# First attention: the context is turned by transposing DMAs instead of by TensorE, and split one batch ahead

## The chip, the core and the metric

The kernel runs on one core of one Trainium2 chip. The metric is the device time of one execution in microseconds (us), lower is better. TensorE multiplies matrices, VectorE (DVE) and ScalarE (ACT) work element by element, GpSimd (POOL) does little here, SyncE (SP) only issues transfers. SP and ACT have a DMA queue each; each engine carries out its own instructions in order.

## The reference

Four layers on x [4, 256, 512]; only the first is changed. Its features are a context of 1601 rows per batch:

```python
Q = jnp.einsum('btx,dx->btd', text, Wq) + bq          # text = layernorm(x)
K = jnp.einsum('bpx,dx->bpd', features, Wk) + bk
attn = softmax(jnp.einsum('btd,bpd->btp', Q, K) / sqrt(512))
x = x + jnp.einsum('btp,bpd->btd', attn, features)
x = x + ternary_ffn(layernorm(x), w_up, w_down)
x = x + xattn(layernorm(x), ctx, Wq1, Wk1, Wv1, Wo1)  # 32 heads, keys and values from the same context
x = x + lora_ffn(x)
```

## The kernel before

Every operand of a big product is split into two fp16 halves, high and low, and `mm3` makes three matmuls of each product. The context of a batch is 13 tiles of 128 rows (the last has 65).

`prepare` loads the weights (SP's queue), splits them, multiplies Wq by Wk into M (`m_split`), and makes the layer norm's statistics. `load_context` has loaded the first batch's context by then.

`attention0` loops over 4 batches. In a batch, in TensorE's order:

1. The layer-normed tokens (`xln`) are turned (8 fp32 transposes).
2. **Turning the context**: for each of the 13 tiles ACT rounds it to fp16 (`natural_hi`), DVE takes the rest (`nat`, low half), TensorE turns both halves with 4 transposes each into PSUM, DVE copies the turned high half to `ctx_T` and ACT the low one.
3. Keys of the second attention's head 0 (`keys(b, 0)`), queries of the first attention (`xT` by M), keys of head 1, scores, keys of heads 2 and 3, with softmax and the turned probabilities between them. Keys go out to DRAM (`k_scr`) from SP's queue.
4. `attend(b, 0)`, the first 128 tokens' weighted context (pv 0), then **the values' products**: 13 tiles of 12 matmuls, each result split by ACT and DVE into `v_stage`, with the second 128 tokens' probabilities turned among the first four tiles; then `attend(b, 1)` (pv 1).

Beside it runs a stream of 16 weight pieces per batch (`wp_raw`, 256 KB each) for the later layer: ACT's queue loads piece i+1 and stores piece i-1 while ACT and DVE split piece i. One such step follows each of the 13 value tiles, and ACT waits there for the piece's load (L421) ahead of the next value tile. SP also loads pieces of the feed-forward weights (`fp_raw`, four pairs per batch, L351 and L352), each after DVE has summed the pair before (`magnitudes`, L556); the third pair is summed after value tile 5. The staged values go to `v_scr` (L366) in two parts of four stores.

Two PSUM banks serve keys, queries, pv and values in turn (`p_order`), so TensorE may run one result ahead of ACT and DVE. The second attention already uses transposing DMAs from SP's queue, of 15 blocks of 128 columns each:

```python
sp.dma_start_transpose(pT[:, h % 2, 0:KT1, q * 128:(q + 1) * 128], hl[:, q, 0, :]).then_inc(t_done[q], 16)  # L1167
```

Of the kernel before, what the change touches and what calls it, by code (L numbers as in the profile page):

```python
# [50 lines left out]
CUT0 = banks(NC)  # L51

# [26 lines left out]
def layer_norm_stats(nc, dve, chain, K, stats, s_var, s_pow, moments):  # L79
# [5 lines left out]
    chain(last)  # L85
# [17 lines left out]
def build(nc, x, ctx4, Wq0, bq0, Wk0, bk0, Wup, Wdn, Wq1, Wk1, Wv1, Wo1, baseW, gateW, loraA, loraB, out):  # L103
# [5 lines left out]
    with ExitStack() as keep:  # L109
# [14 lines left out]
        with ExitStack() as a:  # L124
# [6 lines left out]
                "loaded": a.enter_context(nc.semaphore("ctx_loaded")),  # L131
# [8 lines left out]

def load_context(sp, M, ctx4, b):
    sp.dma_start(M["ctx"][:, 0:KT0 - 1, :],
                 ctx4[bass.ds(b, 1), 0:(KT0 - 1) * 128, :].rearrange("a (t p) d -> p (a t) d", p=128)
                 ).then_inc(M["loaded"], 16)
    sp.dma_start(M["ctx"][0:REST, KT0 - 1, :],
                 ctx4[bass.ds(b, 1), (KT0 - 1) * 128:NC, :].rearrange("a p d -> p (a d)")
                 ).then_inc(M["loaded"], 16)


def prepare(nc, ps, K, M, x, ctx4, Wq0, bq0, Wk0, bk0, Wk1, Wv1):  # L150

    with ExitStack() as c:
# [14 lines left out]
        block = c.enter_context(nc.Block())  # L167

        @block.sync
        def _(sp):  # L170
            for i, w in enumerate((Wq0, Wk0, Wk1, Wv1)):
                if i == 2:
                    sp.dma_start(K["x"][:, :, :], x.rearrange("b (q p) d -> p (b q) d", p=128)).then_inc(s_xin, 16)
                sp.dma_start(raw[:, i], w.rearrange("(c p) n -> p c n", p=128)).then_inc(s_w[i], 16)

            load_context(sp, M, ctx4, 0)
            sp.wait_ge(s_xin, 16)

        @block.gpsimd
        def _(pool):  # L180
            nc.gpsimd.memset(K["id32"][:, :], 0.0).then_inc(s_id, 1)
            nc.gpsimd.memset(K["id16"][:, :], 0.0).then_inc(s_id, 1)
            nc.gpsimd.memset(K["mhalf"][:, :], -0.5).then_inc(s_id, 1)
            pool.wait_ge(s_id, 3)
            for m in (K["id32"], K["id16"]):
                nc.gpsimd.affine_select(out=m[:, :], in_=m[:, :], compare_op=ALU.not_equal, fill=1.0, base=0,
                                        pattern=[[-1, 128]], channel_multiplier=1).then_inc(s_id, 1)

            pool.wait_ge(s_var, 1)
            nc.gpsimd.tensor_tensor(M["stats"][2][:, 0, :], M["stats"][1][:, :], K["mhalf"][:, :], ALU.pow).then_inc(s_pow, 1)  # L190

        @block.scalar
        def _(act):
# [3 lines left out]
            for i, dst in enumerate((spl[:, 0, 0], spl[:, 1, 0], K["wk"][:, 0], K["wv"][:, 0])):  # L197
                act.wait_ge(s_w[i], 16)
                nc.scalar.activation(dst, raw[:, i], ACT.Copy, scale=SW).then_inc(s_hi, 1)
            for i in range(DC):  # L200
                act.wait_ge(s_m, i + 1)
                nc.scalar.activation(M["m"][:, 0, i, :], ps[:, i, :], ACT.Copy, scale=1.0 / SW).then_inc(s_mh, 1)

        @block.vector
        def _(dve):

            for i, (hi, lo) in enumerate(((spl[:, 0, 0], spl[:, 0, 1]), (spl[:, 1, 0], spl[:, 1, 1]),
                                          (K["wk"][:, 0], K["wk"][:, 1]), (K["wv"][:, 0], K["wv"][:, 1]))):
                if i == 2:
                    dve.wait_ge(s_xin, 16)  # L210
                    layer_norm_stats(nc, dve, Chain(dve, s_ch), K, M["stats"], s_var, s_pow, range(NT))
# [3 lines left out]
                                               ALU.mult, ALU.subtract).then_inc(s_lo, 1)  # L215
            for i in range(DC):
# [12 lines left out]
            nc.vector.tensor_tensor(M["wb"][:, 1, :], wb32[:, :], M["wb"][:, 0, :], ALU.subtract)  # L229

# [21 lines left out]

def attention0(nc, ps, K, M, ctx4, Wq1, Wo1, Wup, Wdn, k_scr, v_scr, wq_scr, wo_scr):


    with ExitStack() as c:
# [6 lines left out]
        raw = M["ctx"]  # L263
        nat = sb("ctx_nat", [128, 2, KT0, D], fp16)
        ctT = sb("ctx_T", [128, 2, DC, NCP], fp16)
# [22 lines left out]
        p_order = [("k", 0, j) for j in range(4)] + [("q", i) for i in range(DC)] + [("c", 0)]  # L288
        p_order += [("k", h, j) for h in (1, 2, 3) for j in range(4)] + [("pv", 0)]
        p_order += [("v", kt) for kt in range(KT0)] + [("pv", 1)]  # L290
# [11 lines left out]
        ctx_loaded, nat_hi, nat_lo = M["loaded"], sem("nat_hi"), sem("nat_lo")  # L302
        f_loaded, f_clamped, f_summed = sem("f_loaded"), sem("f_clamped"), sem("f_summed")

        c_ready, c_free = [sem(f"c_ready{s}") for s in range(2)], [sem(f"c_free{s}") for s in range(2)]
# [17 lines left out]
        def rows(kt):  # L323
            return 128 if kt < KT0 - 1 else REST
# [22 lines left out]
        def _(sp):  # L347
            def ffn_pieces(n):

                sp.wait_ge(f_summed, 2 * n + 2)  # L350
                sp.dma_start(fraw[:, 0, :], Wup[bass.ds(n * 128, 128), :]).then_inc(f_loaded, 16)  # L351
                sp.dma_start(fraw[:, 1, :], Wdn.rearrange("h (q n) -> (h q) n", n=512)[bass.ds(n * 128, 128), :]  # L352
                             ).then_inc(f_loaded, 16)

            def stores(b):
                for h in range(KVH):

                    sp.wait_ge(k_staged, b * KVH + h + 1)
                    sp.dma_start(k_scr[bass.ds(b, 1), h].rearrange("a p n -> p (a n)"),
                                 kst[:, h % 2].rearrange("p s n -> p (s n)")).then_inc(k_stored[h % 2], 16)  # L360
                    ffn_pieces(b * KVH + h)
                for k, (t0, t1) in enumerate(VPARTS):

                    sp.wait_ge(v_staged, b * 2 + k + 1)
                    for h in range(KVH):
                        sp.dma_start(v_scr[bass.ds(b, 1), h, :, t0 * 2 * HD:t1 * 2 * HD].rearrange("a p n -> p (a n)"),  # L366
                                     vst[:, h, t0:t1].rearrange("p t s n -> p (t s n)")).then_inc(v_stored, 16)


            sp.sem_inc(f_summed, 2)  # L370
            with sp.Fori(0, NB - 1) as b:

                sp.wait_ge(nat_lo, (b + 1) * KT0)
                load_context(sp, M, ctx4, b + 1)
                stores(b)
            stores(NB - 1)

# [13 lines left out]
        def _(act):  # L391
# [8 lines left out]

            def natural_hi(kt):
                nc.scalar.activation(nat[0:rows(kt), 0, kt, :], raw[0:rows(kt), kt, :], ACT.Copy,
                                     scale=SX).then_inc(nat_hi, 1)
# [53 lines left out]
            with act.Fori(0, NB) as b:  # L457
                load_piece(b, 0)
                act.wait_ge(ctx_loaded, (b + 1) * 32)
                natural_hi(0)  # L460
                for kt in range(KT0):
                    if kt + 1 < KT0:
                        natural_hi(kt + 1)

                    act.wait_ge(c_ready[1], b * KT0 + kt + 1)
                    nc.scalar.activation(ctT[:, 1, :, kt * 128:kt * 128 + rows(kt)],
                                         ps[:, 2 + kt % 2, 0:256].bitcast(fp16).rearrange("p (c n) -> p c n", c=DC)
                                         [:, :, 0:rows(kt)], ACT.Copy).then_inc(c_free[1], 1)
# [6 lines left out]
                keys_hi(b, 0)  # L475
                for i in range(DC):

                    n = pj["q", i]
                    act.wait_ge(p_ready, p_at(b, "q", i))
                    nc.scalar.activation(q32[:, i, :], pbank(n)[:, 0:NTOK], ACT.Identity, bias=M["qb"][:, i:i + 1],  # L480
                                         scale=SQ / math.sqrt(D) / (SX * SW)).then_inc(p_free[n % 2], 1)
                for i in range(DC):

                    n = pj["q", i]
                    act.wait_ge(p_free[n % 2], b * (PJ // 2) + n // 2 + 2)
                    nc.scalar.activation(qT[:, 0, i, :], q32[:, i, :], ACT.Copy).then_inc(q_hi, 1)
                keys_hi(b, 1)
# [4 lines left out]
                keys_and_exps(b, 3, 1)  # L492
                weights_hi(b, 2)

                act.wait_ge(v_stored, 32 * KVH * (b + 1))
                for kt in range(KT0):
# [4 lines left out]
                    if kt < NG:  # L501
                        probs_hi(b, 1, (kt,))
# [3 lines left out]
                act.wait_ge(p_ready, p_at(b, "pv", 1))  # L506

        @block.vector
        def _(dve):
# [56 lines left out]
            def attended(b, q):  # L566
# [5 lines left out]
                if q < QT - 1:  # L572

                    dve.wait_ge(p_free[n % 2], b * (PJ // 2) + n // 2 + 2)
                    row_moments(nc, K, b * QT + q)

            with dve.Fori(0, NB) as b:
                chain = Chain(dve, chain_s, b * CH)
# [6 lines left out]
                for kt in range(KT0):  # L585

                    r = rows(kt)
                    dve.wait_ge(nat_hi, b * KT0 + kt + 1)
                    lo(nat[0:r, 1, kt, :], raw[0:r, kt, :], SX, nat[0:r, 0, kt, :], nat_lo)

                    dve.wait_ge(c_ready[0], b * KT0 + kt + 1)
                    nc.vector.tensor_copy(ctT[:, 0, :, kt * 128:kt * 128 + r],
                                          ps[:, kt % 2, 0:256].bitcast(fp16).rearrange("p (c n) -> p c n", c=DC)
                                          [:, :, 0:r]).then_inc(c_free[0], 1)
# [5 lines left out]
                keys_lo(b, 0)  # L600
                for i in range(DC):
# [1185 lines left out]
```

## Time and profile before

| | us |
|---|---|
| median of 3 runs (2487.5 to 2495.84) | 2489.06 |
| the profiled execution, its own time | 2489.4 |
| its span in the trace | 2487.6 |
| `prepare`, to the first `xln` | 38.3 |
| `attention0`, to the next block's first load | 38.3 to 583.7 |
| TensorE busy in the span | 2309.4 (93%) |

The table is read as follows: the profiled execution is one execution, 1.8 us longer than its span, and sums are made against it. Busy TensorE is not TensorE at its best: in a stretch at the lower clock it is just as busy.

### The profile page before, as it was taken

The page shows a single profiled execution, that of the slowest core. Times are in us where ns is not written, and L with a number is a line of the kernel's source. Part 1 is how long each engine was busy: PE and PEld are TensorE (multiplying, and loading weights), DVE is VectorE, ACT ScalarE, POOL GpSimd, SP SyncE. Part 2 cuts the span into 40 slices and gives each one's busy share as a digit, 9 for nine tenths or more (in the row PEclk, how much of TensorE's full clock was granted, in tenths as well). Part 3 has the DMA queues.
Part 4 walks back from the last instruction along what each step waited for, and adds up shares of the span by engine and source line. Part 5 has one row for each costly group of instructions (what it writes and reads, how often), then busy time and mean ns, then how long its engine had stood idle before and what let it go on. Part 6 is the DMA issues. An engine that isn't in the chain of part 4 may idle for free. (4 is left out here: it accounts for less than half of the span.)

```text
span 2487.6 us, 42824 instructions
## 1 busy us (share of the span) xinstructions
PE 2309.4 (93%) x15656; PEld 1494.1 (60%) x15664; DVE 1800.0 (72%) x2795; ACT 1393.4 (56%) x2143; POOL 9.6 (0%) x19
## 2 busy tenths in 40 slices
PE   6989989895768999999899999999999999999978
PEld 4545454443335667666567676666666667677655
DVE  5353545457767888787788788878888778888866
ACT  4333343433436666666566666656666666666642
POOL 0000000000000000000000000000000000000000
PEclk7999989897889999999999999999999999999999
DMA  5353525236027899899999989999899998999981
GB/s 178 115 197 122 203 96 179 98 120 249 0 95 154 158 183 178 153 189 194 191 167 168 181 158 184 204 181 186 158 177 167 194 208 152 193 167 167 162 144 37
DMA packets 1074320, 398.43 MB, mean 160 GB/s; under 512 B 1019346, under 2 KB 1019346, under 8 KB 1073618
## 3 DMA queue, kind: packets, MB, share of 16 engines
q1 hardware_dynamic: 1054642, 362.33, 72.4%
q10 hardware_dynamic: 19488, 33.57, 4.2%
q8 instruction: 120, 1.97, 0.3%
q14 instruction: 70, 0.57, 0.1%
HBM read 98.52 MB, written 45.63 MB: 58 GB/s over the span
## 5 line engine op out<-in xcount | busy, mean ns | idle before, releaser
L1223 ACT ACTIVATE weights<-ps,row_max 128x1024 f32<-128x1024 f32 (+1 forms) x512 | 525.3, 1031 | 422.0 <-DVE row_max L1294 422.0
L1292 DVE TENSOR_REDUCE row_max<-ps 128x1 f32<-128x1024 f32 (+1 forms) x512 | 552.2, 1120 | 217.2 <-PE ps L58 198.0
L1273 DVE SCALAR_TENSOR_TENSOR weights<-weights,row_sum 128x1857 f16<-128x1857 f32 x256 | 550.0, 2149 | 28.3 <-ACT weights L1229 28.0
L1229 ACT ACTIVATE weights<-weights,row_sum 128x1857 f16<-128x1857 f32 x256 | 472.8, 1847 | 129.5 <-DMA weightsT<-weights 83.2
L56 PE MATMUL ps<-weightsT,values 128*128 128x256 f16 (+1 forms) x1920 | 523.6, 273 | 4.9 <-DMA weightsT<-weights 2.5
L57 PE MATMUL ps<-weightsT,values 128*128 128x256 f16 (+1 forms) x1920 | 523.1, 272 | 0.6 <-issue 0.6
L58 PE MATMUL ps<-weightsT,values 128*128 128x256 f16 (+1 forms) x1920 | 523.3, 273 | 0.0
L56 PE MATMUL ps<-keys,qT 128*128 128x512 f16 (+1 forms) x1024 | 372.9, 364 | 34.2 <-ACT weights L1223 25.9
L57 PE MATMUL ps<-keys,qT 128*128 128x512 f16 (+1 forms) x1024 | 371.5, 363 | 0.0
L58 PE MATMUL ps<-keys,qT 128*128 128x512 f16 (+1 forms) x1024 | 371.0, 362 | 0.0
L56 PEld LDWEIGHTS ps<-weightsT,values 128*128 128x128 f16 (+1 forms) x1920 | 187.6, 98 | 31.8 <-issue 6.3
L57 PEld LDWEIGHTS ps<-weightsT,values 128*128 128x128 f16 (+1 forms) x1920 | 188.0, 98 | 26.3 <-issue 0.8
L58 PEld LDWEIGHTS ps<-weightsT,values 128*128 128x128 f16 (+1 forms) x1920 | 187.6, 98 | 22.0
L56 PEld LDWEIGHTS ps<-keys,qT 128*128 128x128 f16 x1024 | 100.2, 98 | 150.0 <-ACT weights L1223 24.2
L57 PEld LDWEIGHTS ps<-keys,qT 128*128 128x128 f16 x1024 | 101.2, 99 | 108.7 <-issue 4.3
L58 PEld LDWEIGHTS ps<-keys,qT 128*128 128x128 f16 x1024 | 100.2, 98 | 104.5 <-issue 4.5
L56 PE MATMUL ps<-xT,wq_s 128*128 (+1 forms) x512 | 140.0, 273 | 0.9 <-DVE values L1273 0.9
L57 PE MATMUL ps<-xT,wq_s 128*128 (+1 forms) x512 | 140.0, 273 | 0.0
L58 PE MATMUL ps<-xT,wq_s 128*128 (+1 forms) x512 | 139.8, 273 | 0.0
L1223 ACT ACTIVATION_READ_ACCUMULATOR weights<-ps,row_max 128x1 f32 x512 | 100.2, 196 | 0.0
L56 PE MATMUL ps<-wo_s,oT 128*128 128x512 f16 x256 | 97.2, 380 | 2.7 <-DVE oT L1273 2.7
L58 PE MATMUL ps<-wo_s,oT 128*128 128x512 f16 x256 | 96.9, 378 | 0.0
(274 smaller groups left out, 3176.7 us busy)
## 6 DMA issues: line engine op xcount, KB each, us to landing
values<-v_scr SPq DMA_DIRECT2D x16, 832.0 KB, 5.9
k_scr<-k_stage SPq DMA_DIRECT2D x16, 801.0 KB, 4.3
keys<-k_scr SPq DMA_DIRECT2D x16, 801.0 KB, 6.1
ctx_raw<-in_ctx_dram SPq DMA_DIRECT2D x4, 3072.0 KB
wp_raw<-in_L_xattn_Wq_dram ACTq DMA_DIRECT2D x32, 256.0 KB, 2.8
wq_scr<-wp_spl ACTq DMA_DIRECT2D x32, 256.0 KB, 2.1
wp_raw<-in_L_xattn_Wo_dram ACTq DMA_DIRECT2D x32, 256.0 KB, 3.1
wo_scr<-wp_spl ACTq DMA_DIRECT2D x32, 256.0 KB, 2.7
```

What stands on the lines that cost most here:

```text
L56: nc.tensor.matmul(out, a[0], b[0], start=start, stop=False)
L57: nc.tensor.matmul(out, a[0], b[1], start=False, stop=False)
L58: return nc.tensor.matmul(out, a[1], b[0], start=False, stop=stop)
L1223: nc.scalar.activation(sc[:, q, o:o + w], scores_half(f), ACT.Exp, bias=mx[:, q, 2:3], scale=1.0 / (SQ * SX), accum_out=rs[:, q, f:f + 1]) ...
L1229: nc.scalar.activation(hl[:, q, 0, 0:NK], sc[:, q, :], ACT.Copy, scale=rs[:, q, 3:4]).then_inc(h_done, 1)
L1273: nc.vector.scalar_tensor_tensor(dst, src, scale, hi, ALU.mult, ALU.subtract).then_inc(done, 1)
L1292: last = nc.vector.reduce_max(mx[:, q, f:f + 1], scores_half(f), AX.X)
```

## The change

The context's 104 transposes on TensorE per batch and their 26 copies out of PSUM go. In their place 26 transposing DMAs per batch, of four 128-column blocks each, are issued from SP's queue (`turn_context`), each reading a half of one split tile and writing `ctx_T`. The splits of the next batch's tiles (`natural_hi`, `natural_lo`) stand behind the value tiles of the batch before; those of the first batch stand in `prepare`, among the weights' splits. pv 1 stands ahead of the values, and the second tokens' probabilities are turned between the parts of pv 0. Keys of heads 0 and 1 alternate by bank with the queries. `x` and two weights are loaded from ACT's queue. SP's loop is written out; ACT and DVE loop over three batches and the fourth is written out. Four row moments move from the next block into `attended`.

```diff
+def turn_context(sp, M, b, kt):
+    sp.wait_ge(M["nat_hi"], b * KT0 + kt + 1)
+    sp.dma_start_transpose(M["ctT"][:, 0, :, kt * 128:(kt + 1) * 128], M["nat"][:, 0, kt, :]
+                           ).then_inc(M["turned"][kt // 4], 16)
+    sp.wait_ge(M["nat_lo"], b * KT0 + kt + 1)
+    sp.dma_start_transpose(M["ctT"][:, 1, :, kt * 128:(kt + 1) * 128], M["nat"][:, 1, kt, :]
+                           ).then_inc(M["turned"][kt // 4], 16)
+def natural_hi(nc, M, kt):
+    r = context_rows(kt)
+    nc.scalar.activation(M["nat"][0:r, 0, kt, :], M["ctx"][0:r, kt, :], ACT.Copy, scale=SX).then_inc(M["nat_hi"], 1)
+def natural_lo(nc, M, kt):
+    r = context_rows(kt)
+    nc.vector.scalar_tensor_tensor(M["nat"][0:r, 1, kt, :], M["ctx"][0:r, kt, :], SX, M["nat"][0:r, 0, kt, :],
+                                   ALU.mult, ALU.subtract).then_inc(M["nat_lo"], 1)
...
+            load_context(sp, M, ctx4, 0)
+            for kt in range(KT0):
+                turn_context(sp, M, 0, kt)
...
+            context_lo(1)
+            dve.wait_ge(s_xin, 16)
+            layer_norm_stats(nc, dve, Chain(dve, s_ch), K, M["stats"], s_var, s_pow, range(NT))
+            context_lo(2)
+            context_lo(3)
+            weight_lo(2)
...
+            weight_lo(3)
...
+                for kt in range(KT0):
+                    if kt == VPARTS[0][1] + 2:
+                        value_stores(b, 0, *VPARTS[0])
+                    if b < NB - 1:
+
+                        sp.wait_ge(p_ready, p_at(b, "v", kt))
+                        turn_context(sp, M, b + 1, kt)
+                value_stores(b, 1, *VPARTS[1])
...
+                    if more:
+                        if kt % 4 == 0:
+                            act.wait_ge(M["loaded"][kt // 4], b * 16 + 32)
+                        natural_hi(nc, M, kt)
...
+                    if h == 0:
+                        pe.wait_ge(M["turned"][j], (b + 1) * 32 * len(CUT_TILES[j]))
...
+                keys(b, 0, (0,))
+                keys(b, 1, (0,))
...
+                for g in range(NG):
+                    attend(b, 0, CUT_TILES[g], out)
+                    turn(b, 1, (g,))
+                out = p_take(b, "pv", 1)
+                weights_taken(b, 1)
+                attend(b, 1, range(KT0), out)
...
-                    if kt < NG:
-                        turn(b, 1, (kt,))
-                attend(b, 1)
```

**SP's queue around the values of the first batch.** Before, from the last head's key store on (`a_f_summed` is DVE's count of summed pieces):

```order
L359 ISA [waits a_k_staged]
L359 DMA k_scr<-k_stage 128x3204
L350 ISA
L351 ISA [waits a_f_summed]
L351 DMA fp_raw<-in_L_ffn_w_up_dram 128x512
L352 DMA fp_raw<-in_L_ffn_w_down_dram 128x512
L364 ISA
L366 ISA [waits a_v_staged]
L366 DMA v_scr<-v_stage 128x2048
```

In the change, the same place (`a_p_ready` is TensorE's count of finished products):

```order
L427 DMA k_scr<-k_stage 128x3204 [waits a_k_staged]
L416 DMA fp_raw<-in_L_ffn_w_up_dram 128x512 [waits a_f_summed]
L417 DMA fp_raw<-in_L_ffn_w_down_dram 128x512
L167 DMA_TRANSPOSE ctx_T<-ctx_nat 128x4x128 [waits nat_hi,a_p_ready]
L170 DMA_TRANSPOSE ctx_T<-ctx_nat 128x4x128 [waits nat_lo]
```

The transposing DMAs stand between the last feed-forward pair of a batch and its second part of value stores; ten pairs come ahead of the first part's four stores, three pairs behind them.

**TensorE at the start of a batch.** Before, the tokens' transposes are followed by the context's:

```order
L715 MATMUL ps<-id,xln 128x128 [waits a_t_free1,a_xln_ready]
L715 MATMUL ps<-id,xln 128x128 x3
L719 ISA
L723 ISA [waits a_s_free]
L728 MATMUL ps<-id,ctx_nat 128x128 [waits a_c_free0,a_nat_hi]
```

In the change they are followed by the first keys, which wait for the first four turned tiles:

```order
L796 MATMUL ps<-id,xln 128x128 [waits a_t_free1,a_xln_ready]
L796 MATMUL ps<-id,xln 128x128 x3
L752 ISA
L728 ISA [waits ctx_turned0]
L57 MATMUL ps<-ctx_T,wk_split 128x512 [waits a_p_free0]
```

What moved is everything between the tokens' transposes and the first keys: 26 groups of four transposes.

**DVE in `prepare`.** Before, the two later weights' splits (2048 columns each) stand ahead of M's four low halves, and nothing of the context is there:

```order
L95 TENSOR_TENSOR yh<-yh 128x8 [waits p_ch]
L213 SCALAR_TENSOR_TENSOR wk_split<-w_raw,wk_split 128x2048 [waits p_hi,p_var]
L213 SCALAR_TENSOR_TENSOR wv_split<-w_raw,wv_split 128x2048 [waits p_hi]
L218 SCALAR_TENSOR_TENSOR m_split<-ps,m_split 128x512 [waits p_mh] x4
L223 TENSOR_SCALAR q_bias<-ps 128x4 [waits p_col]
```

In the change (the statistics, from L76 on, are cut to their first row):

```order
L181 SCALAR_TENSOR_TENSOR ctx_nat<-ctx_raw,ctx_nat 128x512 [waits nat_hi] x4
L280 SCALAR_TENSOR_TENSOR m_split<-ps,m_split 128x512 [waits p_mh] x4
L181 SCALAR_TENSOR_TENSOR ctx_nat<-ctx_raw,ctx_nat 128x512 [waits nat_hi] x4
L76 BN_STATS row_moments<-x_all 128x6 [waits p_x]
...
L181 SCALAR_TENSOR_TENSOR ctx_nat<-ctx_raw,ctx_nat 65x512 [waits nat_hi]
L266 SCALAR_TENSOR_TENSOR wk_split<-w_raw,wk_split 128x2048 [waits p_hi]
L291 TENSOR_SCALAR q_bias<-ps 128x4 [waits p_col]
```

Thirteen context splits have come in, and statistics and weights' splits now stand behind M.

## Rows read from the trace of the kernel before

**Rows 1.** Windows: stretch, its length, busy us per engine, granted clock, DMA share, GB/s.
```profile
172.80:194.80 22.00, 15.02 (x113) 9.98 (x113) 15.29 (x29) 14.01 (x27) 0.00 (x0) 0.63 0.17 60
194.80:310.00 115.20, 111.34 (x620) 54.81 (x620) 50.02 (x98) 36.99 (x79) 0.00 (x0) 0.98 0.50 173
276.00:292.00 16.00, 16.00 (x75) 7.09 (x74) 9.48 (x16) 7.33 (x13) 0.00 (x0) 1.00 0.73 228
292.00:306.00 14.00, 12.30 (x57) 5.44 (x56) 8.00 (x16) 4.65 (x9) 0.00 (x0) 1.00 0.80 290
```

**Rows 2.** TensorE's timeline between two batches: start, length, line, [idle before, releaser].
```profile
172.50 0.38 PE L58 MATMUL ps<-ctx_nat,probT 65*128 65x512 f16 x1
174.31 1.09 PE L715 MATMUL ps<-id,xln 128*128 128x128 f32 x8 [1.43 <-DVE xln L580]
...
194.80 0.61 PE L56 MATMUL ps<-ctx_T,wk_split 128*128 128x512 f16 x1 [0.67 <-ACT ctx_T L466]
```

**Rows 3.** TensorE's timeline, the waits within the second batch.
```profile
206.16 0.28 PE L56 MATMUL ps<-xT,m_split 128*128 128x256 f16 x1 [1.05 <-DVE k_stage L511]
...
255.72 0.38 PE L56 MATMUL ps<-ctx_nat,probT 128*128 128x512 f16 x1 [1.10 <-DVE k_stage L511]
...
298.22 0.41 PE L56 MATMUL ps<-wv_split,ctx_T 128*65 128x512 f16 x1 [1.27 <-DVE v_stage L511]
...
301.43 0.38 PE L56 MATMUL ps<-ctx_nat,probT 128*128 128x512 f16 x1 [0.44 <-DVE v_stage L511]
```

**Rows 4.** TensorE's timeline, first keys of the first and the last batch.
```profile
57.95 0.61 PE L56 MATMUL ps<-ctx_T,wk_split 128*128 128x512 f16 x1 [0.67 <-ACT ctx_T L466]
...
62.49 0.38 PE L58 MATMUL ps<-ctx_T,wk_split 128*128 128x512 f16 x1
62.71 0.38 PE L56 MATMUL ps<-ctx_T,wk_split 128*128 128x512 f16 x1
...
466.97 0.61 PE L56 MATMUL ps<-ctx_T,wk_split 128*128 128x512 f16 x1 [0.67 <-ACT ctx_T L466]
```

**Rows 5.** DVE's timeline in the preparation and at the first batch's start.
```profile
15.35 4.85 DVE L75 BATCH_NORM_STATS2 row_moments<-x_all 128x6 f32<-128x512 f32 x8 [1.33 <-DMA x_all<-in_x_dram]
...
23.74 2.29 DVE L213 SCALAR_TENSOR_TENSOR wk_split<-w_raw,wk_split 128x2048 f16<-128x2048 f32 x1
...
28.15 2.48 DVE L218 SCALAR_TENSOR_TENSOR m_split<-ps,m_split 128x512 f16<-128x512 f32 x4
...
38.29 1.32 DVE L580 TENSOR_SCALAR xln<-x_all,mv,yh 128x512 f32 x2 [0.66 <-PEq L152]
...
42.20 0.68 DVE L511 SCALAR_TENSOR_TENSOR ctx_nat<-ctx_raw,ctx_nat 128x512 f16<-128x512 f32 x1
```

**Rows 6.** SP's timeline: the second batch's last feed-forward pair, the next block's first loads.
```profile
285.94 0.33 SPq L351 DMA_DIRECT2D fp_raw<-in_L_ffn_w_up_dram  x1
...
583.74 2.49 SPq L808 DMA_DIRECT2D ffn_raw<-in_L_ffn_w_up_dram  x4
```

**Rows 7.** One tile's instructions, `weightsT` (second attention): ns min/median/max, first and last start.
```profile
L1167 SPq DMA_TRANSPOSE weightsT<-weights x256: 1307/2034/9522, 758.8 to 2397.9; - x128
...
DMA to landing us min/median/max: 4.1/4.9/11.5
```

**Rows 8.** SP's timeline in the second attention, transposing DMAs one behind another.
```profile
1017.92 3.04 SPq L1167 DMA_TRANSPOSE weightsT<-weights  x1
1021.00 2.93 SPq L1169 DMA_TRANSPOSE weightsT<-weights  x1
```

**Rows 9.** Landing of `wp_raw` loads in 270:290 (eight), then in 290:306 (four).
```profile
DMA to landing us min/median/max: 2.7/2.9/4.0
...
DMA to landing us min/median/max: 3.1/4.4/6.0
```

**Rows 10.** Timelines: ACT's last weight piece of batch 2, TensorE's last value tile of batch 4.
```profile
304.30 0.63 ACT L421 ACTIVATE wp_spl<-wp_raw 128x512 f16<-128x512 f32 x1 [0.94 <-DMA wp_raw<-in_L_xattn_Wo_dram]
...
570.23 0.41 PE L56 MATMUL ps<-wv_split,ctx_T 128*65 128x512 f16 x1 [0.66 <-DVE v_stage L511]
```

More of the change, by code:

```diff
@@ L51 @@
 CUT0 = banks(NC)
+CUT_TILES = [range(4 * j, min(4 * j + 4, KT0)) for j in range(len(CUT0))]
 def mm3(nc, out, a, b, start, stop):
@@ L84, in layer_norm_stats @@
         last = row_moments(nc, K, n)
-    chain(last)
+    if moments:
+        chain(last)
     for n in range(NT):
@@ L321, in pbank @@
             return ps[:, PB + n % 2, :]
[L323 to L324 removed]
+        rows = context_rows
         def t_at(b, *job):
@@ L361, in stores @@
                     ffn_pieces(b * KVH + h)
[L362 to L375, printed above, removed]
@@ L378, in _ @@
+            for b in range(NB):
+                batch(b)
             for s in k_stored:
@@ L455, in probs_hi, with query, query_hi, batch @@
                                          ACT.Copy, scale=SP_).then_inc(t_hi, 1)
-            with act.Fori(0, NB) as b:
-                load_piece(b, 0)
[L459 to L468, printed above, removed]
+            def query(b, i):
+                n = pj["q", i]
+                act.wait_ge(p_ready, p_at(b, "q", i))
+                nc.scalar.activation(q32[:, i, :], pbank(n)[:, 0:NTOK], ACT.Identity, bias=M["qb"][:, i:i + 1],
+                                     scale=SQ / math.sqrt(D) / (SX * SW)).then_inc(p_free[n % 2], 1)
+            def query_hi(b, i):
+                n = pj["q", i]
+                act.wait_ge(p_free[n % 2], b * (PJ // 2) + n // 2 + 2)
+                nc.scalar.activation(qT[:, 0, i, :], q32[:, i, :], ACT.Copy).then_inc(q_hi, 1)
+            def batch(b, more):
+                load_piece(b, 0)
                 for q in range(QT):
@@ L474, in _ @@
                                          scale=SX).then_inc(t_hi, 1)
[L475 to L487, printed above, removed]
+                for j in range(2):
+                    keys_hi(b, 0, (j,))
+                    keys_hi(b, 1, (j,))
+                    query(b, 2 * j)
+                    query(b, 2 * j + 1)
+                    query_hi(b, 2 * j)
+                    query_hi(b, 2 * j + 1)
+                for j in range(2, 4):
+                    keys_hi(b, 0, (j,))
+                    keys_hi(b, 1, (j,))
                 weights_hi(b, 0)
@@ L584, in _, with query_lo, batch @@
                                             ALU.mult).then_inc(xln_ready, 1)
[L585 to L594, printed above, removed]
+            def query_lo(b, i):
+                dve.wait_ge(q_hi, b * DC + i + 1)
+                nc.vector.tensor_tensor(qT[:, 1, i, :], q32[:, i, :], qT[:, 0, i, :], ALU.subtract).then_inc(q_lo, 1)
+            def batch(b, more):
+                chain = Chain(dve, chain_s, b * CH)
                 for q in range(QT):
@@ L637, in _ @@
                         magnitudes(b, 2 + kt // 9)
-                row_sum(b, 1, chain)
+                    if kt == 10 and more:
+                        tokens(b + 1)
                 n = pj["v", KT0 - 1]
@@ L642, in _ @@
                 dve.sem_inc(v_staged, 1)
-                attended(b, 1)
                 assert chain.n == CH, chain.n
+            tokens(0)
+            with dve.Fori(0, NB - 1) as b:
+                batch(b, True)
+            batch(NB - 1, False)
         @block.tensor
@@ L675, in scores, with keys @@
                     last.then_inc(s_ready, 1)
-            def keys(b, h):
-                for j, (o, w) in enumerate(CUT0):
+            def keys(b, h, some=range(4)):
+                for j in some:
+                    o, w = CUT0[j]
+                    if h == 0:
+                        pe.wait_ge(M["turned"][j], (b + 1) * 32 * len(CUT_TILES[j]))
                     out = p_take(b, "k", h, j)
@@ L707, in attend, with query @@
                                kt == 0, kt == KT0 - 1)
+                if tiles[-1] == KT0 - 1:
+                    last.then_inc(p_ready, 1)
+            def query(b, i):
+                out = p_take(b, "q", i)
+                for j in range(DC):
+                    last = mm3(nc, out[:, 0:NTOK], [M["m"][:, s, j, i * 128:(i + 1) * 128] for s in range(2)],
+                               [xT[:, s, j, :] for s in range(2)], j == 0, j == DC - 1)
                 last.then_inc(p_ready, 1)
@@ L738, in _ @@
                     pe.wait_ge(t_free[n % 2], b * (TJ // 2) + n // 2 + 2)
-                for i in range(DC):
-                    out = p_take(b, "q", i)
-                    for j in range(DC):
-                        last = mm3(nc, out[:, 0:NTOK], [M["m"][:, s, j, i * 128:(i + 1) * 128] for s in range(2)],
-                                   [xT[:, s, j, :] for s in range(2)], j == 0, j == DC - 1)
-                    last.then_inc(p_ready, 1)
+                query(b, 0)
+                query(b, 1)
+                keys(b, 0, (1,))
+                keys(b, 1, (1,))
+                query(b, 2)
+                query(b, 3)
+                keys(b, 0, (2,))
+                keys(b, 1, (2,))
                 out = p_take(b, "c", 0)
```

184 lines of the change are left out of this document (104 added, 80 removed).

## The prediction

> **What bounds the kernel now.** I read the windows of the first attention first. Between two batches lie 22.0 us in which TensorE is busy 15.0 us, all of it transposes, at a mean granted clock of 0.63 and with the DMA engines used 0.17 of the time; in the 115.2 us behind them it is busy 111.3 us at 0.98 [rows 1]. So a batch is TensorE's own work plus a serial turnover, and the turnover is what to look at. TensorE's timeline gives its edges: the last product of a batch starts at 172.50, the tokens' transposes follow at 174.31 behind a wait for `xln`, the first keys at 194.80 [rows 2]. First keys of the first and the last batch start at 57.95 and 466.97 [rows 4], three periods: (466.97 - 57.95) / 3 = 136.3 us each.
>
> The waits inside a batch are four, 1.05 + 1.10 + 1.27 + 0.44 = 3.9 us [rows 3]. One more loss shows in the spacing: eleven key matmuls take from 57.95 to 62.49, 0.41 us each, the later ones 0.22 [rows 4]. The engine comes out of the turnover at the lower clock level (1.2 GHz) and loses 4.54 - 11 x 0.22 = 2.1 us. Without both, a batch is 115.2 - 3.9 - 2.1 = **109.2 us** of TensorE's work from first keys to last product.
>
> I make the sum against the profiled execution's own 2489.4 us; the median, 2489.06, is practically the same. About 0.3% (7 us) is what a measurement of this kernel tells from no change.
>
> **The three later turnovers.** The 104 transposes and their 26 copies go; the tokens' transposes stay, 1.1 us [rows 2], and as DVE makes `xln` behind value tile 10 and pv 1 is finished before the values, their wait goes. TensorE should not fall idle long enough to leave the upper clock, so the 2.1 us go too. What comes instead, from keys to keys:
>
> - The queries need `xT`, from ACT and DVE. Behind the last value tile ACT still has a weight piece: it splits the last one at 304.30, when tile 12's products, started at 298.22, ended near 300.8 [rows 3, 10]. Piece, store, two halves of `xT` and the first keys' split end some 6.5 us after tile 12; TensorE has 1.1 us of transposes and 5.2 us of keys (24 matmuls) until then. I take 2 us (0.5 to 4).
> - Alternating keys and queries on two banks: 0.6 instead of the 1.05 (bounds 0 and 1.05). The wait at head 3 stays, 1.1.
> - pv 1 now starts right after its last probabilities are turned; their split by ACT and DVE, two short operations, stands open: 1 us (0 to 2).
> - In the values DVE gets a tile's split (0.68 us [rows 5]) into each 2.6 us step, which then holds three such splits, 2.1 us. Where a feed-forward sum joins it, twice, and `xln` once, the step overflows. Two banks cover part: 1 us (0 to 3).
> - The DMAs themselves, below: 3 + 1.5 us.
>
> 109.2 + 1.1 + 2 + 0.6 + 1.1 + 1 + 1 + 4.5 = 120.5 us, so each of three periods gains 15.8 us: **-47.5 us**.
>
> **When the transposing DMAs run, and what one costs.** The code issues a pair per value tile, but the order shows the last feed-forward pair ahead of them on SP's queue, and that waits until DVE has summed the third pair, behind value tile 5. Its load went out at 285.94 [rows 6], 14.9 us before the values ended near 300.8. So all pairs start some 15.5 us before the values' end (call it E; a little earlier against it since the values get longer), with several tiles queued up. Ten pairs, four stores (2 MB, 7 us at the 290 GB/s of [rows 1]), two pairs for tiles 10 and 11, and 2 us to land (4.9 landing against 3.1 spacing [rows 7, 8]): with p us each, tile 11 is turned at E - 15.5 + 24p + 7 + 2. The keys of tiles 8 to 11 come at E + 1.1 + 5.2 + 2 + 2.9 + 5.2 + 2.9 = E + 19.3, so nothing waits up to p = 1.07.
>
> The trace has only DMAs of 15 blocks; ours have 4. Two of those follow each other 3.08 us apart [rows 8], by size 0.82; the shortest issue, 1.31 [rows 7], by size 0.35, is the floor, and the median issue unscaled, 2.03, the ceiling if size did not matter. I take 0.82, as the time of one should follow its bytes, but only half that pace up to E, where weight pieces and feed-forward loads already hold the DMA engines 0.73 of the time [rows 1]. Then 9 or 10 are done by E, the rest and the stores by E + 20.9: 1.5 us late. The Trainium skill, "DMA: Bandwidth & Descriptors", Latency and other measured facts, gives a DMA transpose 261 GB/s; the 15 blocks (491,520 bytes) in 3.08 us make 160 GB/s, so the trace is slower. By the page one costs an estimated 0.50 us, nothing would be late, and the sum would be about 4.5 us lower.
>
> What they cost others: each step waits for a piece's load. Beside the value stores the loads landed in 4.4 us instead of 2.9 [rows 9], and TensorE lost 1.27 + 0.44 us over some four tiles [rows 3], 0.43 a tile. The transposing DMAs lie beside seven tiles: 3 us. The bounds are 0 (pieces have the other queue) and 6 (twice that). The stores' own burst moves behind E, where no pieces are loaded. SP's context load and key stores stand behind all this too; the first key store is due only after keys 0 and 1, some 20 us into the batch.
>
> **The first batch.** DVE sets the end of `prepare`. M's low halves end at 30.6 now, behind two weight splits [rows 5]; without those in front I take 28. Then 4 context splits (2.6), statistics (4.85 plus 3.5 to the next split), 5 splits (3.2), two weights' splits (2.3 each) and 0.8 of small work: 28 + 2.6 + 8.35 + 3.2 + 4.6 + 0.8 = 47.5, and `xln` at 48.2 instead of 38.29. Tokens' transposes at the lower clock and keys follow within 3.2 us, at 51.4 instead of 57.95: **-6.5 us**. Loads cover: 7 MB behind the first two weights at 290 GB/s are in by about 34; a delay of `x` beyond 30.6 adds itself in full.
>
> **The last batch** loses its cover. Before, pv 1 (39 matmuls, 8.4 us) ran while the last pieces and the second value stores went out; tile 12 starts at 570.23, its products end near 572.8, and the next block loads at 583.74 [rows 6, 10], 10.9 us later. Now the values are last and those 10.9 us stand open. From keys: 109.2 + 2 + 0.6 + 1.1 + 1 + 1.7 (piece waits as in [rows 3]) + 10.9 = 126.5 against 583.74 - 466.97 = 116.8: **+9.7 us**. The next block saves four row moments (half of 4.85 [rows 5]), of which I take 1 us, since its weights' load must land too: **-1 us**.
>
> Sum: -47.5 - 6.5 + 9.7 - 1 = -45.3, **2444 us**.
>
> **Rivals.**
>
> 1. *There is room for the DMAs*: no piece is delayed, nothing is late, DVE and `xT` cost 0.5 us each. Period 114 us, gain 3 x 22.3 = 67: 2425. For it: 0.17 and 0.50 DMA share over turnover and batch [rows 1]. Against: 0.73 to 0.80 where they run.
> 2. *They crowd*: p = 1.3 makes 5.4 us late instead of 1.5, and pieces lose 6 instead of 3: 6.9 us more per period, 2465.
> 3. *Small ones cost as much as large ones*, SP's queue becomes the bound and TensorE waits at the keys of tiles 8 to 11. At p = 2.03 it waits 24p - 25.8 = 22.9 us, 21.4 more than forecast: 2444 + 64 = 2508, slower. It decides from p = 1.77, where the lateness eats all 45.3 us. For it: the issue median [rows 7]. Against: that issue mostly waits behind a transfer four times as long.
> 4. *They don't overlap at all*: each waits for the one before to land. Even at the shortest landing, 4.1 us [rows 7], the lateness is 72.6 us and the time 2657. Against: issues 3.08 us apart with 4.9 us to land. In this direction points the Trainium skill, "VectorE: DVE Perf Modes", The three transpose paths: 1309 ns for one 128x128 block by DMA, 390 by TensorE. By that a DMA of four blocks would take an estimated 5.2 us and the kernel about 2740; here 15 blocks land in 4.1 us, 0.27 a block at most, so the trace disagrees.
> 5. *No change to tell*: the gains meet a lateness near p = 1.7, or a later load of `x`; 2482 to 2496.
>
> **How the numbers follow.** Forecast 0.58 (its own range 2434 to 2456), rival 1 0.16, rival 2 0.13, rival 3 0.08, rival 4 0.02, rival 5 0.03. Faster are the first three: 0.87; same 0.03; slower 0.10. The range 2423 to 2472 holds these three with the bounds of the waits and leaves out the rest.
>
> **What would show it.** Right: first keys near 51, then some 120 us apart; TensorE's clock at its upper level across turnovers; transposing DMAs starting behind value tile 5, about a us apart; `wp_raw` landings of 3.5 to 4.5 us there; some 11 us without TensorE after the last value tile of the last batch. Wrong: keys waiting for `ctx_T` by more than a few us; issues of 2 us or more; value tiles more than 3.2 us apart; DVE ending `prepare` past 52.

## The result, and the profile after

The changed kernel takes **2461.81 us** (median of 4 runs, 2460.68 to 2465.77) against 2489.55 before: ratio 0.9889, 95% interval 0.9871 to 0.9907, so 27.7 us faster where 45.3 were forecast. The profiled execution took 2460.68 us (span 2458.9). With the span cut at the first keys of each batch, as in [rows 4], and at TensorE's first product of the next block (584.10 before, 558.69 after), it stands so:

| part | forecast us | measured us |
|---|---|---|
| first keys | -6.5 (51.4) | +3.1 (61.04) |
| three periods | -47.5 (120.5 each) | -41.8 (120.0, 123.0, 124.2) |
| last batch | +9.7 | +13.3 (130.4) |
| next block and rest | -1 | -3.3 |
| sum | -45.3 | -28.7 |

Of the last row's 3.3 us, 1.3 show in the next block's longest wait (8.24 us for 9.52); the other 2 lie behind it and were not traced.

TensorE's timeline after; here are the seven rows on which the reading rests:

```profile
59.29 1.97 PE L796 MATMUL ps<-id,xln 128*128 128x128 f32 x8 [18.97 <-DVE xln L644]
61.04 0.63 PE L57 MATMUL ps<-ctx_T,wk_split 128*128 128x512 f16 x1
...
173.26 0.39 PE L57 MATMUL ps<-wv_split,ctx_T 128*128 128x512 f16 x1 [3.20 <-DVE v_stage L578]
...
188.22 0.28 PE L57 MATMUL ps<-xT,m_split 128*128 128x256 f16 x1 [1.83 <-DVE k_stage L578]
202.28 0.39 PE L57 MATMUL ps<-ctx_T,wk_split 128*128 128x512 f16 x1 [3.19 <-DMA ctx_T<-ctx_nat]
...
326.11 0.39 PE L57 MATMUL ps<-ctx_T,wk_split 128*128 128x512 f16 x1 [3.09 <-DMA ctx_T<-ctx_nat]
...
558.69 0.98 PE L920 MATMUL ps<-tot,ones 128*128 128x1 f32 x4 [10.48 <-DVE tot L899]
```

The first keys are late, as they wait for `xln`; the queries wait 1.83 us; the keys of tiles 8 to 11 wait for `ctx_T`, 3.19, 3.09 and (in the last batch) 1.92 us, which [rows 3] knew nothing of; and the tail of the last batch stands open for 10.5 us. Why `xln` is late shows on DVE and on SP, at the end of `prepare`; first DVE's timeline:

```profile
45.52 2.28 DVE L266 SCALAR_TENSOR_TENSOR wv_split<-w_raw,wv_split 128x2048 f16<-128x2048 f32 x1
57.92 1.68 DVE L644 TENSOR_SCALAR xln<-x_all,mv,yh 128x512 f32<-128x512 f32 x2 [10.11 <-PEq L187]
```

DVE is done with `prepare` at 47.8, 0.3 us from the forecast, and stands idle for 10.11 us. SP's timeline there, and around the values of the first batch:

```profile
54.65 1.26 SPq L167 DMA_TRANSPOSE ctx_T<-ctx_nat  x1
55.96 1.26 SPq L170 DMA_TRANSPOSE ctx_T<-ctx_nat  x1
...
161.87 0.44 SPq L417 DMA_DIRECT2D fp_raw<-in_L_ffn_w_down_dram  x1
162.41 1.20 SPq L167 DMA_TRANSPOSE ctx_T<-ctx_nat  x1
163.66 1.26 SPq L170 DMA_TRANSPOSE ctx_T<-ctx_nat  x1
...
191.19 3.12 SPq L441 DMA_DIRECT2D v_scr<-v_stage  x4
194.42 2.53 SPq L167 DMA_TRANSPOSE ctx_T<-ctx_nat  x1
...
202.24 1.26 SPq L170 DMA_TRANSPOSE ctx_T<-ctx_nat  x1
```

SP is the last engine in `prepare`: its last transposing DMA is issued from 55.96 to 57.22, and `xln`, in the next block, starts 0.7 us later. The 26 go out one behind another from 17.19 on: the first eight take 16.5 us, in a stretch where they and the loads of `prepare` together move 320 GB/s, the other 18 follow at 1.31 us from one to the next. In the loop the first one goes out right behind the feed-forward pair, as forecast. The instructions of the tile over the whole run (count; duration ns min/median/max; first and last start):

```profile
L167 SPq DMA_TRANSPOSE ctx_T<-ctx_nat x52: 1196/1230/2895, 17.2 to 449.2; - x52
L170 SPq DMA_TRANSPOSE ctx_T<-ctx_nat x52: 1198/1270/3616, 18.6 to 450.4; - x52
```

One of 4 blocks holds SP for 1.2 us at least, where one of 15 blocks held it for 1.31 at least [rows 7]: the shortest issue hardly grows with the blocks. And the windows (stretch, its length, TensorE busy and instructions, granted clock, DMA share, GB/s), cut into the values (141.10, 265.50 and 390.00 on) and the products between first keys and values:

```profile
141.10:181.00 39.90, 36.59 (x165) 0.96 0.83 201
181.00:265.50 84.50, 75.88 (x466) 1.00 0.58 188
265.50:304.00 38.50, 35.04 (x165) 1.00 0.80 199
304.00:390.00 86.00, 77.20 (x467) 0.98 0.59 188
390.00:428.30 38.30, 35.14 (x166) 1.00 0.80 199
428.30:512.70 84.40, 77.04 (x467) 0.98 0.49 154
```

The 22 us of turnover at a clock of 0.63 [rows 1] are gone, and the clock is 0.96 to 1.00 in all of these stretches.

### The profile page after: what moved, and what is told of

Its sections match the earlier page's. It is cut to its first block and busy times, and to the rows that moved or that the text cites. A ratio compares the mean times of both kernels' runs of the same rounds, so it can differ in the third digit from the quotient of the medians.

```text
span 2458.9 us, 41427 instructions
## 1 busy us (share of the span) xinstructions
PE 2255.6 (92%) x15240; PEld 1460.0 (59%) x15248; DVE 1776.8 (72%) x2743; ACT 1365.2 (56%) x2091; POOL 10.6 (0%) x20
## 5 line engine op out<-in xcount | busy, mean ns | idle before, releaser
L57 PEld LDWEIGHTS ps<-weightsT,values 128*128 128x128 f16 (+1 forms) x1920 | 187.6, 98 | 28.7 <-issue 3.3
```

What stands on the lines that cost most here:

```text
L57: nc.tensor.matmul(out, a[0], b[0], start=start, stop=False)
```

## The experiments

The theory after the result: a transposing DMA costs SP 1.2 to 1.3 us whatever its size, so SP's queue sets the end of `prepare` and makes tiles 8 to 11 late. The rival: the DMA engines are crowded, by bytes. In the diffs `tile` stands for the 128 columns of tile kt; semaphores and lines that only follow from those shown are left out. "Kernel before" was run beside each; its median lay between 2486.26 and 2489.68.

| experiment | us, median | ratio to before, 95% interval |
|---|---|---|
| e1 tiles 9 to 12 late | 2450.39 | 0.9849 (0.9836 to 0.9862) |
| e2 one transposing DMA per tile | 2449.47 | 0.9840 (0.9817 to 0.9864) |
| e3 feed-forward pair behind | 2474.60 | 0.9942 (0.9928 to 0.9956) |
| e4 none in the loop | 2442.82, one run | - |
| e5 = e1 and last batch in the old order | 2443.02 | 0.9814 (0.9801 to 0.9828) |
| e6 = e1 and value stores behind | 2449.08 | 0.9840 (0.9822 to 0.9858) |
| e7 = e1 with plain copies | 2435.94, one run | - |
| e8 = e1 and four piece buffers | 2448.63 | 0.9847 (0.9829 to 0.9864) |
| e9 = e5 and five pieces in the heads | 2445.70 | 0.9841 (0.9828 to 0.9855) |
| e10 = e2, last batch and pieces as in e9 | 2433.24 | 0.9785 (0.9771 to 0.9799) |

**e1: who ends `prepare`.**

```diff
-            for kt in range(KT0):           # prepare, SP
+            for kt in range(9):
...
+            for kt in range(9, KT0):        # attention0, first on SP
+                turn_context(sp, M, 0, kt)
             for b in range(NB):
                 batch(b)
```

> Only the transposes of tiles 0 to 8 stand in the weight preparation; those of tiles 9 to 12 are the first DMAs that SP issues in attention0. Theory (SP spends about 1.25 us on each transpose, so 26 of them and not VectorE set the preparation's end): 8 transposes fewer are 10 us, the preparation ends with VectorE near 48 us, the first layernorm starts near 49 and the first batch's keys near 51.5 instead of 61.0; total 2450 to 2454, against 2461.8. Rival (the data is late, not the issue: keys need the turned tiles and wait for them): the keys start at 51.5, but stop for ctx_T at tile 9 for several us; total 2457 to 2462.

TensorE's timeline has its first keys at the time that the theory gave, and no wait behind them for the late tiles:

```profile
49.43 1.96 PE L798 MATMUL ps<-id,xln 128*128 128x128 f32 x8 [9.11 <-DVE xln L646]
51.18 0.63 PE L57 MATMUL ps<-ctx_T,wk_split 128*128 128x512 f16 x1
```

Eight DMAs fewer ahead of the block's end are worth 9.9 us there and 11.4 in the total. The data was not needed earlier; only SP's issuing was in the way.

**e2: price per instruction or per block.** The halves of `ctx_nat` lie side by side per tile, and one DMA turns 8 blocks.

```diff
-    sp.dma_start_transpose(M["ctT"][:, 0, :, tile], M["nat"][:, 0, kt, :])
...
-    sp.dma_start_transpose(M["ctT"][:, 1, :, tile], M["nat"][:, 1, kt, :])
+    sp.dma_start_transpose(M["ctT"][:, :, :, tile].rearrange("p s c n -> p (s c) n"),
+                           M["nat"][:, kt].rearrange("p s d -> p (s d)"))
```

> High and low part of a tile's context lie beside each other, and one transpose of 8 blocks turns both: 13 per batch instead of 26, the same bytes. Theory (the price is per instruction): each is still issued in 1.2 to 1.4 us, the preparation's last one near 48 us instead of 57, the three turnovers lose their waits for ctx_T (8.2 us in total); total 2440 to 2450. Rival (the price goes with the blocks): each takes 2.4 to 2.6 us on SP, the preparation ends at 57 to 59 and the waits stay; total 2459 to 2464.

The total is at the theory's edge, and the trace says both are half right. SP's instructions in 0:62 (`prepare`), then in 131:174 (the first batch's values), then a row of its timeline there:

```profile
L168 SPq DMA_TRANSPOSE ctx_T<-ctx_nat x13: 1232/1287/5964, 18.0 to 46.2; - x13
...
L168 SPq DMA_TRANSPOSE ctx_T<-ctx_nat x9: 1249/2334/4074, 152.6 to 172.9; - x9
...
152.62 24.88 SPq L168 DMA_TRANSPOSE ctx_T<-ctx_nat  x10
```

In `prepare` 8 blocks cost SP what 4 did, 1.29 us, the first keys start at 51.5, and the waits for `ctx_T` are gone. Beside the weight pieces the median is 2.33: ten in a row take SP 24.9 us, where the first twenty of 4 blocks took 28.8 (162.41 to 191.19). The values' stretches take 43.0, 42.0 and 41.6 us instead of 39.9, 38.5 and 38.3. I read this as SP standing behind the DMA engines there; the share of 0.84 in the first of these stretches fits that, but no run shows it by itself.

**e3: an earlier start.** The fourth feed-forward pair goes behind tile 6's DMAs.

```diff
-                    ffn_pieces(b * KVH + h)
+                    if h < KVH - 1:
+                        ffn_pieces(b * KVH + h)
...
                 for kt in range(KT0):
+                    if kt == 7:
+                        ffn_pieces(b * KVH + KVH - 1)
```

> The fourth pair of weight pieces of a batch is issued behind the transposes of tile 6 instead of ahead of those of tile 0. Theory (the transposes start late because the pair ahead of them waits for its buffer): they start with the first value tile, some 9 us earlier than 162.4, the keys' waits for ctx_T (3.19, 3.09 and 1.92 us) go; total 2453 to 2457. Rival (the transposes slow the loads of the prepared values by their bytes): the values then wait beside all 13 tiles instead of 10, their waits grow from 11 us to 15 or more, and the total is 2459 to 2464.

The rival is right, and its price was above its range: 12.8 us slower than the changed kernel. The waits for `ctx_T` are gone, but the windows show what the values pay:

```profile
141.30:186.50 45.20, 38.35 (x166) 0.92 1.02 241
...
269.50:310.90 41.40, 36.76 (x166) 0.96 0.99 246
...
395.20:436.20 41.00, 36.72 (x165) 0.96 1.01 248
```

The DMA share is 0.99 to 1.02 throughout: nothing is left. ACT's waits for the loads of pieces show who suffers (141:187 here; in 141:182 of the changed kernel they were 8.4 and 0.7 us):

```profile
ACT wp_spl L488 <- DMA wp_raw<-in_L_xattn_Wo_dram: 14.9, 7, 3.9
...
ACT wp_spl L488 <- DMA wp_raw<-in_L_xattn_Wq_dram: 6.4, 4, 4.1
```

So the late start behind the feed-forward pair, which looked like a loss, spreads the DMAs over the stretch where there is room.

**e4: what all of them cost in the loop.**

```diff
-                        turn_context(sp, M, b + 1, kt)
+                        sp.wait_ge(M["nat_lo"], (b + 1) * KT0 + kt + 1)
+                        sp.sem_inc(M["turned"][kt // 4], 32)
```

> No transposes inside the batch loop; batches 1 to 3 use the context that the preparation turned for batch 0, so the output of those batches is not the reference's. It measures what the 78 transposes of the loop cost together. Theory (they cost the waits for ctx_T, 2.7 us per turnover, and about half of the waits for values, 1.5 to 2 us): the keys' starts lie 115 to 117 us apart instead of 120.3 to 124.2, total 2444 to 2450; the first keys still start near 61. Rival (the values' waits come of the piece loads' own traffic and the rest of the period is not the transposes'): 119 to 121 us apart, total 2453 to 2457.

Periods of 116.4, 118.9 and 117.1 us: two at the theory's 115 to 117, one 1.9 above it, and all below the rival's 119 to 121; the total is 1.2 us below the theory's range. The windows of the same stretches as above:

```profile
140.30:177.00 36.70, 35.12 (x165) 1.00 0.65 218
177.00:260.00 83.00, 77.16 (x466) 0.98 0.42 150
260.00:295.80 35.80, 34.90 (x165) 1.00 0.68 224
295.80:377.20 81.40, 75.59 (x467) 1.00 0.42 153
377.20:412.90 35.70, 34.87 (x166) 1.00 0.68 224
412.90:495.60 82.70, 77.01 (x466) 0.98 0.31 111
```

The values are 3.2, 2.7 and 2.6 us shorter without the DMAs, the products behind them 1.5, 4.6 and 1.7. Share times length also gives an estimate of the DMA engines' own price, with what the DMAs slow each other down by: over the second batch's values and the products behind them 0.80 x 38.5 + 0.59 x 86.0 = 81.5 us with, 0.68 x 35.8 + 0.42 x 81.4 = 58.5 without, so 23.0 us for 26, **0.88 us of all 16 engines each**. Undisturbed, in `prepare` of the changed kernel, it is less: from 33.70 to 57.20 18 of them move all the bytes, at a share of 0.50, which is 0.65 us each.

**e7: is it the turning or the bytes?**

```diff
-    sp.dma_start_transpose(M["ctT"][:, 0, :, tile], M["nat"][:, 0, kt, :])
+    sp.dma_start(M["ctT"][:, 0, :, tile], M["nat"][:, 0, kt, :].rearrange("p (c n) -> p c n", c=DC))
...
```

> The first experiment's kernel with a plain copy of the same bytes in the place of each transpose, so that ctx_T holds untransposed tiles and the output is not the reference's. Theory (it is the transposing that costs SP 1.25 us and the DMA engines 0.9 us each, not the 128 KB): a copy is issued in 0.4 us as the other loads are, the values' stretch takes 36 us as without transposes, no wait for ctx_T is left, periods of 116 to 118; total 2436 to 2441. Rival (the bytes are the price): the stretch stays at 38 to 40 us, periods 119 to 123; total 2447 to 2451.

The time is at the theory's lower edge, but the windows divide it otherwise (values, products, values, products, values); SP's instruction row stands above them:

```profile
L167 SPq DMA_DIRECT2D ctx_T<-ctx_nat x52: 593/672/3058, 17.6 to 418.7; - x52
```

```profile
130.20:170.50 40.30, 36.68 (x165) 0.96 0.79 227
170.50:249.80 79.30, 75.39 (x466) 1.00 0.55 186
249.80:287.00 37.20, 35.06 (x165) 1.00 0.78 225
287.00:370.00 83.00, 76.79 (x466) 0.98 0.57 187
370.00:408.90 38.90, 36.60 (x165) 0.96 0.79 230
```

The values take about as long as beside transposing DMAs (e1: 40.0, 38.4, 39.2): what they pay is the bytes' price, or that of their packets, which this run can't tell apart, as the copies make practically as many (1,129,347 in the whole execution against 1,131,012 in e1). By the same working as in e4 a copy takes (0.78 x 37.2 + 0.57 x 83.0 - 58.5) / 26 = 0.69 us of the DMA engines, so the turning adds 0.2 by this estimate. What it adds on SP is 0.6 us each (0.67 to 1.25), and the lateness of `ctx_T` is gone with it.

**e5: the tail of the last batch.**

```diff
-            with pe.Fori(0, NB) as b:
+            with pe.Fori(0, NB - 1) as b:
+                batch(b, True)
+            order(p_last)
+            batch(NB - 1, False)
...
```

Here `batch` is the loop's body, which takes pv 1's product behind the values where its second argument is False (that hunk is left out); `p_last` is the banks' order for that, and DVE follows it.

> The first experiment's kernel (tiles 9 to 12 late, 2450.39 us) with one thing more: in the last batch alone, which turns nothing, PE takes the values ahead of the second query tile's product with the context, as the kernel before did. Theory (the last batch's tail is open because nothing of PE lies behind the values; the product is 13 tiles of 0.65 us, 8.5 us): PE's wait for the sums of the next block falls from 10.4 us to about 2, the last batch from 131.4 to about 123; total 2440 to 2443. Rival (the tail waits for stores and loads that follow the last value, which PE's order doesn't move): the wait only moves, total 2447 to 2452.

The last batch takes 122.7 us, and TensorE's timeline has a wait there like that of the kernel before (1.66 us):

```profile
544.27 0.58 PE L946 MATMUL ps<-tot,ones 128*128 128x1 f32 x4 [2.15 <-DVE tot L925]
```

The total falls by 7.4 us against e1; the profiled execution gave part back in longer waits for `ctx_T` (11.4 us in three).

**e6 and e8: two ways to relieve the loop that don't.**

```diff
-                    if kt == VPARTS[0][1] + 2:                          # e6
-                        value_stores(b, 0, *VPARTS[0])
...
+                value_stores(b, 0, *VPARTS[0])
                 value_stores(b, 1, *VPARTS[1])
```
```diff
-        wraw = sb("wp_raw", [128, 2, 512], fp32)                       # e8
+        wraw = sb("wp_raw", [128, 4, 512], fp32)
...
-                if i + 1 < NP:
-                    load_piece(b, i + 1)
+                if i + 3 < NP:
+                    load_piece(b, i + 3)
...
```

> The first experiment's kernel with the first part of the value stores issued behind tile 12's transposes instead of between tiles 9 and 10. Theory (the keys wait for ctx_T because SP issues four stores, 3.1 us, and a first transpose of 2.5 us behind them): the last transposes are issued 4 us earlier, the keys' waits for ctx_T (8.1 us, 3 times) fall below 2 us, and the period by 1.5 to 3; total 2442 to 2446. Rival (the DMA engines are behind, not SP): the last transposes land as late as before; total 2449 to 2452.

> The first experiment's kernel with four raw buffers for the weight pieces, so that each load is issued three pieces ahead instead of one. Theory (the transposes make a piece's load land later, 3 to 7 us, and a load issued one piece, 3 us, ahead then holds ScalarE, VectorE and PE): the values' waits (10.2 us) fall to 3 or less, total 2441 to 2445. Rival (the DMA engines have no time left in that stretch, so loads issued earlier only wait longer): the waits stay within 3 us of 10.2, total 2447 to 2452.

Neither differs from e1 by what can be told. In e6 no key waits for `ctx_T`, as the theory said, but the wait comes back at another place: the stores now stand ahead of the first key store on SP, and ACT may not overwrite `k_stage` until that has landed. SP's timeline, then ACT's waits in 196:215:

```profile
188.55 7.41 SPq L440 DMA_DIRECT2D v_scr<-v_stage  x8
196.01 3.07 SPq L155 DMA_DIRECT2D ctx_raw<-in_ctx_dram  x3
199.12 1.08 SPq L159 DMA_DIRECT2D ctx_raw<-in_ctx_dram  x1
200.25 0.35 SPq L427 DMA_DIRECT2D k_scr<-k_stage  x1
```

```profile
ACT k_stage L503 <- DMA k_scr<-k_stage: 15.6, 1, 15.6
```

TensorE lost 5.05 us there at 213.39. In e8 the values' waits are 10.4 us against 10.2, but not for the rival's reason. ACT's waits in 130:170, where e1 has 8.6 us for loads in 131:171:

```profile
ACT wp_spl L487 <- DMA wo_scr<-wp_spl: 7.3, 4, 3.7
```

No wait for a load is left there, nor in the next two batches' values; ACT waits as long for the stores of the pieces, which have two buffers (`wp_spl`) as before. So the loads did come in time, and the next transfer of the same stream took their place. Four buffers for both were not tried.

**e9 and e10: a version from the parts.**

```diff
-                weights_hi(b, 2)                       # ACT, behind the last probabilities; DVE alike
+                for i in (2, 3, 4):
+                    weights_hi(b, i)
...
-                    weights_hi(b, kt + NP - KT0)       # beside value tile kt
+                    if kt + 5 < NP:
+                        weights_hi(b, kt + 5)
```

> The fifth experiment's kernel (tiles 9 to 12 late, last batch in the old order, 2443.02 us) with two weight pieces of each batch moved from the values' stretch to the products ahead of it, so that 11 pieces instead of 13 lie beside the values and none beside the last two tiles. Theory (the values' stretch is held by the DMA engines, which the pieces' loads and stores and the transposes share): the stretch shrinks from 38 to 40 us towards the 36 us that it took without transposes, and the layernorm's split no longer stands behind a piece; 1.5 to 3 us per batch, total 2432 to 2438. Rival (the pieces hold the products as they held the values: VectorE comes late to the second product's sum, and the first values wait for its bank): the gain is given back, total 2440 to 2446.

> One transpose of 8 blocks per tile, last batch in the old order, five weight pieces in the heads. Theory (with fewer bytes beside the values the 8-block transposes fit, and the keys' waits for ctx_T, 11.4 us in the fifth experiment, are gone): total 2430 to 2437, below the ninth experiment's. Rival (an 8-block transpose takes the DMA engines as long as two of 4, and the values' stretch stays at 42 us as in the second experiment): total 2438 to 2446, not below the ninth's.

e9 gains nothing, though not for the rival's reason: DVE's late sum costs TensorE 0.5 us, as it did in e5. The queries no longer wait, so TensorE is at the keys of tiles 8 to 11 sooner; but these tiles land 61 us behind the values' first product as in the changed kernel (191.26 - 129.84; 202.28 - 141.12), and it waits for them instead. Its waits in 50:570:

```profile
PE ps L57 <- DMA ctx_T<-ctx_nat: 14.7, 3, 6.6
```

Nor are the values shorter than in e5 with two pieces fewer. The first batch's lose 4.03 us in one wait (162.65), behind one load for which ACT waits 5.86 us; it was issued at 155.06, four microseconds after the first of the queued transposing DMAs. So the wait hangs on one load at the start of the burst; that there are fewer pieces does not help it. With half as many DMAs on SP (e10) the wait for `ctx_T` is gone. The values still are no shorter (the rival's half), but the products behind them wait 1.1 us at most at a time, at the full clock; e10's windows:

```profile
128.70:171.40 42.70, 36.62 (x165) 0.92 0.84 192
171.40:249.90 78.50, 75.42 (x467) 1.00 0.63 200
249.90:290.70 40.80, 36.58 (x166) 0.96 0.82 199
290.70:369.10 78.40, 75.32 (x466) 1.00 0.63 201
```

2433.24 us, the best here: 2.15% below the kernel before, 28.6 below the changed kernel.

## Why the prediction was right in sign and 17 us off

- **"DVE sets the end of `prepare`."** This step failed, with 9.6 of the 16.6 us (2460.7 against 2444.1 in the profiled execution). DVE's own sum held (47.8 for 47.5). But SP was left out of that block, though its 26 DMAs are part of it: eight of them beside the loads and 18 at 1.31 us from one to the next, the last ends at 57.2. e1 takes eight of them out of the block, and the first keys start at 51.18, where 51.4 was forecast.
- **"I take 0.82, as the time of one should follow its bytes."** Mis-sized. The rows with 15 blocks [rows 7, 8] were known, and none with 4; the floor that was scaled by size (0.35) was the wrong reading, and 1.31 unscaled the right one. The estimated 0.50 us by the Trainium skill, "DMA: Bandwidth & Descriptors", Latency and other measured facts, is further off: 131,072 bytes in 1.31 us are 100 GB/s where the page has 261. In the loop the wrong price cost little, and that is luck: the four stores took 3.1 us of SP and not the 7 assumed for them, the half pace assumed up to E (1.64 us) was slower than the measured one, and the first DMA went out some 18 us before the values ended, not 15.5. From the first DMA at 162.41 to tile 11's landing at 202.28 are 39.9 us, where the sum has 36.4. The keys waited 3.2, 3.1 and 1.9 us instead of 1.5.
- **What they cost the values, 3 us.** Right: 3.2, 2.7 and 2.6 by e4. The cause was named rightly too, the pieces' loads, though it is mostly one load per batch (3.20 us at 173.26) and not a little per tile, and e8 puts the pieces' stores beside them; e3 shows that it is the DMA engines' time, and e7 that it is hardly the turning.
- **The queries' 2 us, pv 1's 1 us.** Right: 1.83, 2.74 and 2.33; 0.85 each. The first period's 120.0 for 120.5 is luck: the waits for queries and `ctx_T`, 3.5 us of the sum, stand behind the first keys of a later batch and do not fall into it. What it loses instead is clock, by an estimate of 1.7 us in its first 5.0 (granted 0.66) and of 1.6 in its values (0.96). The next two periods hold the wait for `ctx_T`, and the third a clock of 0.98 behind its first keys.
- **The last batch.** The open tail was right (10.9 us from the last values' start at 547.83 to the next block's product at 558.69), and e5 closes it. The sum had the waits in its values (1.5 us for 1.7), but missed that the last turnover's wait for `ctx_T`, 1.9 us, falls into this batch, and a clock of 0.98 in the 84.4 us ahead of its values, an estimated 1.7.
- **The rivals.** Rival 2, crowding at p = 1.3, gave 2465 and is nearest to the measured time, and its price of 1.3 us was right, but not its place: the lateness came to 2.7 us on average, not 5.4, and the loss lay in the preparation. Rivals 3 and 4 fell; rival 3 had the mechanism (size does not matter) at a price of 2.03 that SP's rows after don't show.

Open is why the clock reads 0.92 in the first values' stretch of e2, e3 and e10 and 0.96 in that of the changed kernel. The longest wait there is 4.50, 2.97, 6.04 and 3.20 us; no run separates a wait's length from its place.

## What to carry to other kernels

Count what a queue issues in every block that the change touches, also where another engine ends the block now: 26 instructions of 1.3 us or more on an engine that had only loads to issue were the new end. When a DMA's price is taken from one of another size, keep the unscaled price as the first choice unless two sizes show a slope. And a transfer that comes earlier is not better by itself: where the DMA engines are full (e3), or where another store stands behind it on the queue (e6), the wait moves on.

## What the runs showed of the hardware

- A transposing DMA from SBUF to SBUF holds SP's queue for 1.20 us at least, 1.23 to 1.27 in the middle, for 4 blocks of 128x128 in 2-byte numbers, and for 1.23 at least, 1.29 in the middle, for 8 (e2, in `prepare`); a plain copy of the 4 blocks for 0.59 at least, 0.67 to 0.70 in the middle (e7).
- Of the DMA engines' time one of 4 blocks takes an estimated 0.88 us beside other traffic (e4), a plain copy of the same bytes 0.69 (e7). With no other transfer it is 0.65 (changed kernel, 33.70 to 57.20).
- Beside weight pieces at a DMA share of 0.84 the 8-block instruction holds SP for 2.33 us (median, e2).
